# Other slots for the copies, projections and sums inside each tile of a two-branch Mamba kernel

## The diff under test

The same instructions are issued, in another order: the table of slots is new, with the sessions, the copies of the sums (take) and the gates at other slots. GpSimd multiplies by C three slots behind its dbx instead of four, and PE's sums come four slots behind instead of three.

```diff
 SCHEDULE = {
-    "z0": (0, 1), "z1": (1, 2), "x0": (2, 3), "x1": (3, 4), "z2": (4, 5), "z3": (5, 6), "c0": (6, 7), "y3": (6, None),
-    "c1": (8, 9), "x2": (8, 10), "x3": (10, 11), "c2": (10, 12), "c3": (12, 13), "out0": (13, 14), "out1": (15, 15),
-    "y0": (16, None), "xp": (18, 19), "dt0": (19, 20), "dt1": (20, 21), "dt2": (21, 22), "dt3": (22, 23), "y1": (23, None),
-    "fa0": (24, 25), "fa1": (25, 26), "y2": (29, None), "fb0": (30, 31), "fb1": (31, 31),
+    "z0": (0, 0), "x0": (0, 0), "x1": (0, 2), "z1": (0, 3), "z2": (2, 4), "z3": (2, 5), "c0": (4, 5), "c1": (6, 8),
+    "y3": (7, None), "x2": (9, 10), "x3": (10, 11), "c2": (11, 12), "c3": (12, 13), "y0": (13, None), "out0": (15, 17), "xp": (16, 19),
+    "out1": (18, 20), "dt0": (19, 22), "dt1": (19, 22), "fa0": (21, 23), "dt2": (21, 23), "dt3": (22, 24), "fa1": (23, 26), "y1": (24, None),
+    "y2": (31, None), "fb0": (31, 31), "fb1": (31, 31),
 }
 FRONT = ("x0", "x1", "c0", "c1", "x2", "x3", "c2", "c3", "xp", "dt0", "dt1", "dt2", "dt3")
 BACK = ("y3", "out0", "out1")
-SILU_Z_AT, SILU_X_AT, SOFTPLUS_AT = 8, 16, 24
-TAKE_Y_AT = {4: 3, 12: 0, 20: 1, 28: 2}
-GATE_AT = {7: 3, 16: 0, 24: 1, 31: 2}
+SILU_Z_AT, SILU_X_AT, SOFTPLUS_AT = 9, 16, 25
+TAKE_Y_AT = {5: 3, 13: 0, 22: 1, 28: 2}
+GATE_AT = {8: 3, 15: 0, 25: 1, 29: 2}
 DTX_AT, LATE_DTX_AT = {29: 0, 30: 1}, {6: 2, 7: 3}
...
-POOL_LAG, SUMS_LAG = 4, 3
+POOL_LAG, SUMS_LAG = 3, 4
```

## The program it belongs to

```python
xz = u @ in_w.T
x, z = jnp.split(xz, 2, axis=-1)                       # 512 channels each
xc = conv_b + sum((xpad[:, k:k + L, :] * conv_w[:, k] for k in range(4)))
x = silu(xc)
xdbl = x @ xp_w.T                                      # 16 for dt, 16 for B, 16 for C
dt = softplus(xdbl[..., :16] @ dt_w.T + dt_b)
dA = exp(dt[..., None] * A)                            # 16 states per channel
dBx = (dt * x)[..., None] * Bm[:, :, None, :]
h = a * h + bx                                         # scan over the 56 steps
y = einsum('bdn,bn->bd', h, c) + x * Dp
out = (y * silu(z)) @ out_w.T
...
out = einsum('oc,bchw->bohw', cat_conv_w, cat) + cat_conv_b + x
```

## Baseline

| | before |
|---|---|
| median of 3 runs | 6061.89 us (6054.81 to 6066.19) |
| profiled execution, time / span | 6065.44 / 6063.2 us |
| GpSimd busy | 5070.2 us (84%) |
| VectorE busy | 5064.5 us (84%) |
| PE busy, weight loads | 5156.5 us (85%), 3743.4 us (62%) |
| ScalarE busy | 3544.2 us (58%) |
| mean granted PE clock | 0.88 of full speed |
| from 1000 to 2000 us: GpSimd / VectorE / PE / ScalarE busy | 926.10 / 900.97 / 858.51 / 639.64 us |
| from 4000 to 5000 us: the same | 900.35 / 873.46 / 887.73 / 631.42 us |

### Its profile

How to read it: one execution, slowest core, us unless ns; L and a number is a source line. 1 busy time by engine, 2 the same in 40 slices (tenths; PEclk the granted TensorE clock), 3 DMA queues, 4 the chain that set the end, 5 groups by cost and what they waited for, 6 DMA issues and landing times. The chain is left out here.

```text
span 6063.2 us, 71214 instructions
## 1 busy us (share of the span) xinstructions
PE 5156.5 (85%) x26046; PEld 3743.4 (62%) x26046; DVE 5064.5 (84%) x3469; ACT 3544.2 (58%) x5534; POOL 5070.2 (84%) x2582
## 2 busy tenths in 40 slices
PE   6968888888888888888868888898889898989887
PEld 5846565666566566566545566566666666666664
DVE  3459899898989898998959989888888888888882
ACT  0056666666666666666636666666666666666662
POOL 0069999999989899999949999898989898888892
PEclk9989898888989897988879988898989898989888
DMA  4132323132322323131321322223232323232323
GB/s 152 70 112 91 102 64 107 62 104 65 102 77 89 98 71 104 63 107 62 104 71 61 102 83 83 97 94 115 88 120 84 118 85 117 86 116 89 113 84 115
DMA packets 242209, 564.60 MB, mean 93 GB/s; under 512 B 29154, under 2 KB 116066, under 8 KB 240324
## 3 DMA queue, kind: packets, MB, share of 16 engines
q1 hardware_dynamic: 231492, 542.49, 27.1%
q10 hardware_dynamic: 10368, 17.57, 0.8%
HBM read 499.84 MB, written 60.13 MB: 92 GB/s over the span
## 5 line engine op out<-in xcount | busy, mean ns | idle before, releaser
L959 POOL TENSOR_TENSOR dbx<-dtx,b_all 128x896 f32<-128x896 f32 x1792 | 3705.0, 2098 | 152.7 <-DVE mamba_ps L903 149.9
L784 ACT ACTIVATE mamba_ps<-dt,w 128x448 f32<-128x448 f32 x3584 | 2131.7, 629 | 1250.6 <-DVE hc L910 1058.3
L903 DVE TENSOR_TENSOR_SCAN mamba_ps<-mamba_ps,dbx 128x896 f32<-128x896 f32 x1232 | 2486.0, 2018 | 419.6 <-ACT mamba_ps L784 335.6
L732 PEld LDWEIGHTS mamba_ps<-ident,hc 128*112 128x112 f32 x14336 | 1837.8, 148 | 647.4 <-issue 385.1
L732 PE MATMUL mamba_ps<-ident,hc 128*112 128x128 f32 x14336 | 2084.8, 300 | 169.0 <-POOL hc L966 89.2
L910 DVE TENSOR_TENSOR hc<-mamba_ps,c_all 128x896 f32<-128x896 f32 x1232 | 1341.5, 1089 | 137.3 <-DVE mamba_ps L903 3.4
L966 POOL TENSOR_TENSOR hc<-hc,c_all 128x896 f32<-128x896 f32 x560 | 1171.8, 2092 | 296.2 <-DVE hc L903 293.5
L903 DVE TENSOR_TENSOR_SCAN hc<-mamba_ps,dbx 128x896 f32<-128x896 f32 x560 | 1128.0, 2014 | 106.9 <-ACT mamba_ps L784 106.9
L637 PE MATMUL mamba_ps<-u,w 128*128 128x448 f32 x1792 | 820.1, 584 | 190.3 <-DVE sz L892 111.3
L646 PE MATMUL mamba_ps<-x,taps 128*128 128x448 f32 (+3 forms) x1792 | 698.4, 533 | 0.2
L637 PEld LDWEIGHTS mamba_ps<-u,w 128*128 128x128 f32 x1792 | 331.2, 203 | 427.7 <-issue 260.8
(11 more groups left out here) (105 smaller groups left out, 3056.2 us busy)
## 6 DMA issues: line engine op xcount, KB each, us to landing
b_all<-bc_scratch SPq DMA_DIRECT2D x448, 448.0 KB, 5.9
c_all<-bc_scratch SPq DMA_DIRECT2D x448, 448.0 KB, 5.7
u<-u_scratch SPq DMA_DIRECT2D x56, 448.0 KB, 3.3
y_scratch<-ytok SPq DMA_DIRECT2D x56, 448.0 KB, 3.3
src<-y_scratch SPq DMA_DIRECT2D x80, 224.0 KB, 4.1
xb<-in_x SPq DMA_DIRECT2D x4, 3136.0 KB, 11.9
u_scratch<-ub ACTq DMA_DIRECT2D x28, 448.0 KB, 8.1
src<-in_x SPq DMA_DIRECT2D x40, 224.0 KB, 4.9
```

The source lines that it names most:

```text
L732: ins = nc.tensor.matmul(y_ps[j % 2][:, c * 128:(c + 1) * 128], hc[g][:, e * T + c * TCH:e * T + (c + 1) * TCH], ident[:, :], start=False, ...
L784: ins = nc.scalar.activation(decay[g % 2][:, e * T:(e + 1) * T], blk(dt[t % 2], j), ACT.Exp, scale=w[:, c:c + 1])
L903: nc.vector.tensor_tensor_scan(dst, h, dbx[n % BX_RING][:, :], 0.0, ALU.mult, ALU.add).then_inc(scan_done, 1)
L959: nc.gpsimd.tensor_tensor(view(dbx[n % BX_RING], 0, [[T, 2], [1, T]]), view(dtx, j * T, [[0, 2], [1, T]]), view(b_all, 2 * g * T, [[T, 2], ...
```

## Measured

Run time went down by 5.7%.

| | before | after |
|---|---|---|
| median of 4 runs | 6060.89 us (6054.81 to 6066.19) | 5717.60 us (5713.19 to 5719.99) |
| ratio, 95% interval | | 0.9433, 0.9417 to 0.9449 |
| profiled execution's span | 6063.2 us | 5710.7 us |
| GpSimd / VectorE busy, share of the span | 84% / 84% | 89% / 88% |
| mean granted PE clock | 0.88 | 0.93 |

A forecast was written before the change was run, and what follows sets the result against it. VectorE and GpSimd were taken to carry the time together inside the scans. Savings of 36 x 4 + 20 x 1 = 164 us from 6,062 gave 5,898 us, range 5,820 to 6,020.

The forecast's parts named there:

- The main cause: Output copies before ScalarE's silu session: the second waits 3.46 us for its projection, and VectorE idles 1.89 and 1.98 us.
- Silu session: ScalarE's silu session: VectorE's idle before and behind it, 1.9 + 2.0 us saved in a tile without final pieces.
- dt and softplus: At dt and softplus: about 1.5 us saved in a tile without final pieces.
- The 1.4 us given back at busy banks: PE stops at busy banks (x1 and z1 in slot 0, y0 in slot 13): some 1.4 us a tile returns.
- Tiles with final pieces: 20 of 56 tiles: z0, x0 copied right behind fb0, fb1, and fa0 between dt blocks; 1 us saved each.
- The ceiling: GpSimd's busy share allows at most 7.4% of a 97.7 us tile, 7.2 us, to be saved.
- The sum of 164 us: Whole kernel: 36 tiles at 4 us and 20 tiles at 1 us saved make 164 us.
- The lags: PE's sums trail four slots, so PE waits less for VectorE and GpSimd; no separate size given.
- The other side: PE, blocked at busy banks, falls behind; final tiles lose 4 us each, others gain nothing: 6,140 us; chance of slower 0.11.

## Looking back

### Why the prediction had the mechanism and not the size

**The main cause, right.** The prediction said that the copies of the output projection come too early, make ScalarE late for the silu of x, and so let VectorE wait. In the kernel before, ScalarE copied the two blocks of the output projection at slots 14 and 15, right before it switched tables for the silu of x, and each time the projection was not finished (3.5 us of waiting for the second). ScalarE came late into a session of 4.3 us (two table loads and one silu), and VectorE, whose scans need ScalarE's decays, idled 4.0 us a tile in slots 15 to 17. Moving the output projection and the two items around it (y0 and xp) was enough to take the kernel to 5779.7 us, 285 of the 343 us; moving the output projection alone gave 191 us (5876.3 us). Putting these items back to their old slots in the changed kernel cost 266 us (5983.5 us). What the move alone leaves to the whole change, 58 us, is about the idle that it leaves ahead of slots 21 and 23 to 25 (68 us over the kernel, 12 with all parts): the later dt copies and the later copy of the sums of block y1 take it away. Put back alone into the changed kernel, these cost 156 us (5873.2 us).

**Silu session, right in size.** The prediction counted 1.9 + 2.0 us a tile there. Measured in tiles without final pieces, slots 15 to 17: 4.0 us before, 0.23 after.

**dt and softplus, too small.** About 1.5 us a tile were counted for the waits around the copies of dt. The idle in slots 23 to 26 fell from 2.4 to 0.2 us a tile. What the prediction missed is why the dt copies waited: PE stood idle 2.58 us before dt0, for the copy of xp, the granted clock behind it was 0.51, and a dt block took 1.86 us in place of 1.01. The new place of the second output block fills just this gap. The move of the output projection thus cured a stretch that it does not touch: with it alone the idle of slots 23 to 25 fell from 124 to 27 us over the kernel, though xp, dt and softplus stayed where they were.

**The 1.4 us given back at busy banks, wrong.** The prediction took 1.4 us a tile off, as PE would stop where the bank of its next item is still full. PE does stop there, 68.5 us in 31 waits for the copies of z within 2000 us, but nobody pays: in the tiles without final pieces GpSimd, which now sets the pace, stands idle 6.4 of 1,500 us. Nor were such stops new: before the same matmuls waited 68.9 us in 2000 us for a gate of VectorE, and from 1000 to 2500 us all of PE's waits add up to 214 us before and after. Putting the z and x blocks back to their old slots left the time where it was (5722.1 against 5717.6 us, ratios 0.9428 and 0.9433 with overlapping intervals).

**Tiles with final pieces, the step that failed most.** For the 20 tiles that also make pieces of the final convolution 1 us a tile was counted, since z0, x0 and fa0 would collide with those pieces. These tiles lost 5.6 us of idle (112.9 us over 20 tiles), and take 95.0 us on average where they took 101.1. They have the same output copies and the same silu session as the others: 82.1 us of idle in slots 15 to 17 fell to 4.6, and 38.1 in the dt stretch to 6.2. The wait at the turn of the tile, 3.8 us before, is 3.7 after. The loss was argued from the order of items, and put against a gain that the trace showed in these tiles too.

**The ceiling, right and nearly reached.** The prediction put at most 7.2 us a tile on GpSimd's busy share. A tile without final pieces went from 97.4 us on average to 90.8, and GpSimd is now busy 996 us of 1,000: the gain ended where the next engine stands. The sum of 164 us was less than half of what was gained: with the measured 6.1 us of idle for 36 tiles and 5.6 us for 20 it would have been 332 us.

**The lags, of little weight.** That PE would wait less for VectorE and GpSimd by trailing four slots was named as one of the reasons. It does not wait less than before: its sums waited 169 us for the products over the kernel before and 192 us in the changed one. With both lags put back they waited 341 us, and the kernel took 5732.2 us, 15 us more with intervals that overlap: most of these waits are not paid. The lags do bind other choices: with the dt part alone put back, ScalarE's copy of y1's sums at slot 20 comes ahead of the sums that PE now makes a slot later (4.23 us of waiting in one tile), and the kernel took 5873.2 us.

**The other side** (PE so far behind that the products wait for its sums, 6,140 us) did not come: no wait of VectorE for PE's sums is in the trace of the changed kernel.

### What to carry to other kernels

In a kernel whose engines follow a fixed table of slots, look for the stage where an engine with time to spare (here ScalarE, 58% busy) waits for a just-issued matmul and then has a long indivisible piece to do: that wait is paid by the bounding engine twice, before and behind the piece. Place such copies behind the long piece, and fill PE's gap between two dependent items with an independent one: here this also kept the clock up. For the size, add up the bounding engine's idle time by slot over all kinds of tile, and take off a loss only where the trace shows that the bounding engine would wait for it.

### What the runs showed of the hardware

In the kernel before, PE waited 1.77 and 2.58 us with 4.2 us of matmuls between the two waits, and its granted clock was 1.00 from 2064 to 2074 us and 0.51 from 2080 to 2097 us, with PE busy 16.3 of those 17 us. With the output projection, y0 and xp moved, it fell around one wait of 2.62 us (0.79 from 2074 to 2082 us) and was 1.00 from 2082 to 2088 us. At the lower level eight matmuls of the sums took 1.96 us against 1.04, two of dt 1.86 against 1.01.

A table load took 1.28 us, and the function behind it began 1.29 us after the load had begun, which itself followed the decays at once: a session of two loads and one silu took 4.3 us. The Trainium skill, in "ScalarE: Activation LUTs", section "What ACT_TABLE_LOAD costs", has the same 1283 ns for the load and adds about 1380 ns of drain for each switch; with that, the session would take about 7 us, an estimate by that page. The trace shows no such drain, and the measurement decides.
